# Small steps of the first batch, low parts and the store of a transformer layer's kernel moved between engines, with all five orders rewritten

## The chip, the cores and the metric

The kernel runs on one core of one Trainium2 chip. The metric is the device time of one execution in microseconds. The kernel before was timed three times: 338.31, 338.74 and 339.48 us, median 338.74 us. A profiled execution of it took 339.31 us, of which 336.6 us lie in the span that the profile shows.

The core has five engines: PE (TensorE, matrix products and transposes into eight PSUM banks), DVE (VectorE), ACT (ScalarE), POOL (GpSimd) and SP (SyncE, which here only issues DMAs). Each runs its own list of instructions in order and waits on semaphores.

## The reference

A decoder layer on four sequences (batches) of 256 tokens with 256 features, in float32:

```python
x = x + attn(layernorm(x))             # 16 heads of 16, 4 key/value heads, rotary positions, causal
x = x + cross(layernorm(x), ctx_2048)  # 16 heads of 16 over a context of 256 rows
x = x + ffn(layernorm(x))              # 8 experts of width 176, top 2, and a shared expert of width 352

# attn
qkv = x @ w_attn; q, k rotated; probs = softmax(q k^T / 4, causal); y = (probs v) @ w_proj
return y / sqrt(mean(y*y) + 1e-6) * norm_w
# cross
q = rms_norm(x @ q_w.T + q_b) * norm_q_w;  k = rms_norm(ctx @ k_img_w.T + k_img_b) * norm_k_img_w
return softmax(q k^T / 4) (ctx @ v_img_w.T + v_img_b) @ o_w.T + o_b
# ffn
scores = softmax(x @ gate.T); combine = the two largest of 8
y = sum over experts e of combine[e] * (silu(x @ gate_e) * (x @ up_e)) @ down_e, plus the shared expert
```

## The kernel before

**The work.** The four batches run one behind the other through three stages, self attention ("self_..."), cross attention ("x_...") and feed forward (F, A, M, D), and the order overlaps them: while batch 0 is in feed forward, batch 1 is in cross attention and batch 2 in self attention. A step is written `name number . batch`: `self_s12.1` is the score product of head 12 of batch 1.

**Exact products.** TensorE multiplies float32 values that are split in two: a high part (ACT casts to the reduced format) and a low part (the rest, a subtraction). A product is three matmuls, high by high, low by high, high by low (`product`, L1063 in the profile). So each weight piece goes through three hands: SP loads it to one of two staging buffers, ACT writes the high part, POOL the low part (`W0.0` to `W19.0`, L719), and only then may SP load the piece after the next. Queries and keys are cut into three bf16 parts: `q_hi`, `k_hi` on ACT (L626), `q_rest`, `k_rest` on POOL (L508), `q_mid`, `k_mid` on ACT (L634), `q_low`, `k_low` on POOL (L516).

**The opening.** Batch 0's x and the first weight (w_attn) are loaded; layer norm (ln0s statistics, ln0n the normalised xn on DVE), a transpose on PE (ln0_T), its high and low parts, `qkv0.0` and `qkv1.0` on PE, the rotation on DVE (two products, L851 and L853) and POOL (their sum, L724, `rotated`), the cut into parts, and a transpose of the parts by PE (`self_T`, `self_Tk`).

**Attention.** A first product per head finds each query's largest score: PE `self_m` or `x_m`, then a row maximum on DVE (L904 self, L906 cross). POOL cuts the negated maxima into three parts (`self_neg`, `x_neg`), PE turns them (`self_nm`, `x_nm`), DVE copies them out and SP writes them by a small DMA (L541) into three rows of the query operand. Then the scores come out of PE with the maximum taken off (`self_s`, `x_s`), ACT takes the exponential (L654), PE multiplies by the values (`self_v`, `x_v`, L1205). To the residual of the self attention lead: `self_d`, `self_o` (DVE: denominators, tokens), `self_y` (transpose), `self_proj` (PE; a sum of squares on ACT; a scaling on DVE, L949) and `self_add` (DVE, L955). Then come ln1s, ln1n, ln1_T, xq (the query product of the cross attention, bias on DVE in L882), its cut, and `x_m0.0`.

**Feed forward.** 14 chunks of 128 columns. Position 0 is the shared expert's last part with the router's logits, positions 1 and 2 are the other chunks of the shared expert, positions 3 to 13 the 11 expert chunks (`CHUNKS`, L161). For each: F (PE, 12 matmuls, L1063), tanh (ACT, L676), two products (DVE, L1027 and L1032), for an expert's chunk M (POOL, times the token's weight, L765), A high (ACT, L690), A low (POOL, L759), D (PE, 6 matmuls into one bank, L1281). At the end DVE adds the sum to x (L1036) and SP stores the batch.

**What sets the order.** A table written into the kernel, PLAN, lists the steps of each engine, and the engine runs them in that order. BANKS gives the PSUM bank of every group of products in PE's order, and a product waits until the bank's last user is done. WARM is the number of filler matmuls at `warm0`, `warm1`, ...: products of 128x512 into a bank that nobody reads, placed where PE would stand idle.

## Time and profile before

| | |
|---|---|
| median of three runs | 338.74 us |
| profiled execution | 339.31 us |
| its span | 336.6 us, granted clock 0.995 of full speed on average |
| PE busy | 317.5 us (94%), fillers among it |
| DVE busy | 241.8 us (72%) |
| ACT busy | 193.2 us (57%) |
| POOL busy | 187.2 us (56%) |
| chain that ended last | PE 66%, DVE 16%, POOL 8%, issue 5%, ACT 3%, DMA 2% |

The page cuts the span into 40 slices and gives the busy share of each in tenths. PE's row reads 6999789897999999899999999999999999999993: nearly full from the middle on, with gaps in the first half and at the end. DVE's row is 9 in many of the early slices. A busy share is an average; what matters is where PE had to wait and for whom. "Idle before, releaser" in a row of the timeline says just that.

### The profile page before, as it was taken

The page shows a single profiled execution, that of the slowest core. Times are in us where ns is not written, and L with a number is a line of the kernel's source. Part 1 is how long each engine was busy: PE and PEld are TensorE (multiplying, and loading weights), DVE is VectorE, ACT ScalarE, POOL GpSimd, SP SyncE. Part 2 cuts the span into 40 slices and gives each one's busy share as a digit, 9 for nine tenths or more (in the row PEclk, how much of TensorE's full clock was granted, in tenths as well). Part 3 has the DMA queues.
Part 4 walks back from the last instruction along what each step waited for, and adds up shares of the span by engine and source line. Part 5 has one row for each costly group of instructions (what it writes and reads, how often), then busy time and mean ns, then how long its engine had stood idle before and what let it go on. Part 6 is the DMA issues. An engine that isn't in the chain of part 4 may idle for free.

```text
span 336.6 us, 8098 instructions
## 1 busy us (share of the span) xinstructions
PE 317.5 (94%) x2945; PEld 264.0 (78%) x2946; DVE 241.8 (72%) x645; ACT 193.2 (57%) x434; POOL 187.2 (56%) x328
## 2 busy tenths in 40 slices
PE   6999789897999999899999999999999999999993
PEld 2578557564567788577988999789998889999993
DVE  5489499569949979995977899845996737455431
ACT  2554973787594497376558754675337644453441
POOL 5776789939657534304635684443245326554663
PEclk9999999999899999999999999999999999999999
DMA  7423268245331404005410201112200000000000
GB/s 259 143 64 100 75 175 187 80 121 144 95 83 46 94 35 64 2 5 64 95 35 2 64 2 35 36 31 64 62 4 4 33 2 0 2 2 32 3 0 31
DMA packets 40587, 19.99 MB, mean 59 GB/s; under 512 B 33004, under 2 KB 38860, under 8 KB 40548
## 3 DMA queue, kind: packets, MB, share of 16 engines
q1 hardware_dynamic: 39072, 17.35, 20.7%
q10 hardware_dynamic: 1476, 2.14, 1.8%
q8 instruction: 23, 0.38, 0.5%
q14 instruction: 16, 0.13, 0.1%
HBM read 10.37 MB, written 1.05 MB: 34 GB/s over the span
## 4 chain that ended last, share of the span: by engine, by line
PE 66%; DVE 16%; POOL 8%; issue 5%; ACT 3%; DMA 2%; POOLq 0%; DVEq 0%; ACTq 0%
PE bank L1063 27%; PE bank L1281 10%; PE bank L1205 7%; DVE mx L904 5%; PE bank L1145 3%; DVE mx L906 3%; PE bank L1086 2%; PE bank L1120 2%; PE bank L1182 2%; PE bank L1183 2%; DVE xn L829 2%; PE bank L1176 2%; PE bank L1268 2%; PE bank L1292 1%; PE bank L1178 1%
## 5 line engine op out<-in xcount | busy, mean ns | idle before, releaser
L654 ACT ACTIVATE prob<-bank 128x384 f32<-128x384 f32 (+1 forms) x128 | 62.0, 552 | 20.1 <-PE bank L1183 9.8
L759 POOL TENSOR_TENSOR act_l<-stage,act_h 128x256 fp32r<-128x256 f32 (+1 forms) x56 | 41.1, 738 | 36.1 <-ACT act_h L690 36.1
L765 POOL TENSOR_TENSOR stage<-stage 128x256 f32<-128x256 f32 x44 | 32.5, 739 | 25.4 <-DVE stage L1032 19.6
L1027 DVE SCALAR_TENSOR_TENSOR stage<-stage,bank 128x256 f32<-128x256 f32 (+1 forms) x56 | 23.2, 416 | 30.0 <-ACT stage L676 29.5
L906 DVE TENSOR_REDUCE mx<-bank 128x2 f32<-128x512 f32 x64 | 40.7, 679 | 1.2 <-PE bank L1145 1.2
L690 ACT CAST act_h<-stage 128x256 fp32r<-128x256 f32 (+1 forms) x56 | 22.6, 407 | 28.0 <-POOL stage L765 13.3
L676 ACT ACTIVATE stage<-bank 128x256 f32<-128x256 f32 (+1 forms) x56 | 21.5, 387 | 28.8 <-PE bank L1063 14.5
L1281 PE MATMUL bank<-wd_h,act_h 128*128 128x256 f32 (+1 forms) x112 | 33.9, 303 | 1.8 <-POOL act_l L759 1.8
L904 DVE TENSOR_REDUCE mx<-bank 128x3 f32<-128x384 f32 x64 | 31.9, 550 | 4.6 <-PE bank L1135 4.5
L1063 PE MATMUL bank<-fT_h,wg_h 128*128 128x256 f32 (+1 forms) x112 | 33.9, 303 | 0.2 <-DVE mx L906 0.2
L1281 PE MATMUL bank<-wd_l,act_h 128*128 128x256 f32 (+1 forms) x112 | 31.6, 282 | 0.0
L1281 PE MATMUL bank<-wd_h,act_l 128*128 128x256 f32 (+1 forms) x112 | 31.5, 282 | 0.0
L1063 PE MATMUL bank<-fT_l,wg_h 128*128 128x256 f32 (+1 forms) x112 | 31.4, 280 | 0.0
L1063 PE MATMUL bank<-fT_h,wg_l 128*128 128x256 f32 (+1 forms) x112 | 31.4, 280 | 0.0
L1063 PE MATMUL bank<-fT_h,wu_l 128*128 128x256 f32 (+1 forms) x112 | 31.3, 280 | 0.0
L1063 PE MATMUL bank<-fT_h,wu_h 128*128 128x256 f32 (+1 forms) x112 | 31.3, 279 | 0.0
L1063 PE MATMUL bank<-fT_l,wu_h 128*128 128x256 f32 (+1 forms) x112 | 31.2, 279 | 0.0
L1281 PEld LDWEIGHTS bank<-wd_h,act_h 128*128 128x128 f32 (+1 forms) x112 | 21.1, 189 | 3.6 <-ACT act_h L690 2.5
L1032 DVE SCALAR_TENSOR_TENSOR stage<-stage,bank 128x256 f32<-128x256 f32 (+1 forms) x56 | 23.0, 414 | 1.1
L500 DVE COPY oT<-bank 128x256 f32<-128x256 f32 x32 | 13.4, 419 | 13.4 <-PE bank L1205 12.9
L1063 PEld LDWEIGHTS bank<-fT_h,wg_h 128*128 128x128 f32 (+1 forms) x112 | 20.9, 187 | 1.3 <-issue 0.6
L1145 PE MATMUL bank<-KT_x,QT 96*128 96x256 bf16 x128 | 20.3, 280 | 1.3 <-DVE mx L906 1.0
(190 smaller groups left out, 986.4 us busy)
## 6 DMA issues: line engine op xcount, KB each, us to landing
stage<-in_wg SPq DMA_DIRECT2D x4, 442.0 KB, 4.2
stage<-in_wu SPq DMA_DIRECT2D x4, 440.0 KB, 3.4
stage<-in_wd SPq DMA_DIRECT2D x4, 384.0 KB, 3.1
x_res<-in_x SPq DMA_DIRECT2D x4, 256.0 KB, 7.7
rot<-in_ctxT ACTq DMA_DIRECT2D x4, 256.0 KB, 2.7
out<-x_res SPq DMA_DIRECT2D x4, 256.0 KB, 2.2
rows<-in_rows ACTq DMA_DIRECT2D x1, 896.0 KB, 7.0
stage<-in_w_attn SPq DMA_DIRECT2D x1, 384.0 KB, 3.7
```

Source lines behind the costliest of these rows:

```text
L654: A.activation(prob[:, prob_turn[kind + "_s", b, h], 0:width], banks[kind + "_s", b, h][:, 0:width], ACT.Exp, scale=HD ** -0.5)\
L690: A.copy(act_p[0][0:r, m % 2], act[0:r, m % 2]).then_inc(ah_ready.sem, 1)
L759: L.tensor_tensor(act_p[1][0:r, m % 2], act[0:r, m % 2], act_p[0][0:r, m % 2], ALU.subtract).then_inc(al_ready.sem, 1)
L765: L.tensor_tensor(act[:, n % 2], act[:, n % 2], cb[:, c // 2 % 2, c % 2 * S:(c % 2 + 1) * S], ALU.mult).then_inc(fc_ready.sem, 1)
L904: ins = V.tensor_reduce(mx[:, :, h], ps[:, 0:3 * P].rearrange("p (b k) -> p b k", k=P), AX.X, ALU.max)
L906: ins = V.tensor_reduce(mx[:, 0:TT, h], two(ps[:]), AX.X, ALU.max)
L1027: V.scalar_tensor_tensor(part, part, 1.0, g, ALU.add, ALU.mult).then_inc(fa_ready.sem, 1)
L1032: V.scalar_tensor_tensor(part, part, 0.5, u, ALU.mult, ALU.mult).then_inc(fb_ready.sem, 1)
L1063: ins = e.matmul(out, lhs[i][:, c, lcols], rhs[j][:, c, rcols], start=n == 0, stop=n == len(todo) - 1, skip_group_check=True)
L1145: ins = e.matmul(banks["x_m", b, h][:, t * S:(t + 1) * S], QT[0:SW, h, tile(t)], KT_x[0:SW, h, :], start=True, stop=True, skip_group_check ...
L1205: ins = e.matmul(o, v, p, start=kt == 0, stop=kt == TT - 1, skip_group_check=True, tile_position=(0, VW * j))
L1281: ins = e.matmul(two(Y[:])[:, t], act_p[ai][0:r, m % 2, tile(t)], wd[wi][0:r, c, :], start=m == 0 and t == 0 and i == 0, stop=m == NCH - 1 ...
```

## The change

The edits, and a new order of the whole:

- The low part of the first weight (`W0.0`) is computed on DVE, and in batch 0 so are the rotation's sum (`rot`), `q_rest` and `q_low`. k's steps stay on POOL, later batches' too.
- Batch 0's context goes to another buffer (`oT`, free at that time) and is loaded in the opening; in the kernel before it goes into the rotation's buffer (`rot2`) and waits until the rotation is done. The first copy into `oT` now waits for the context's low part (`cl_ready`).
- The pieces of the weights come in the order w_attn, k_img, v_img, w_proj, q, o in place of w_attn, w_proj, q, k_img, v_img, o.
- ACT has a one-element copy ahead of its list.
- The last two low parts of the last batch (`A12.3`, `A13.3`) are on DVE.
- One chunk of the shared expert goes to the last position.
- The last addition and the store go by halves of 128 tokens.
- PLAN, BANKS and WARM are new throughout. WARM was (12, 8, 23, 12, 15, 8), 78 fillers, and is (12, 7, 21, 5, 5, 3, 2, 6, 2, 2, 12), 77.

```diff
-CHUNKS = [NCH - 1] + list(range(NEC, NCH - 1)) + list(range(NEC))
+CHUNKS = [NCH - 1] + list(range(NEC, NCH - 2)) + list(range(NEC)) + [NCH - 2]
...
+        def context_of(b):
+            return ctxT if b else oT[:, 0:KC]
...
+        def weight_low(e, engine):
+            def step(b, n):
+                e.wait_ge(wh_ready, n + 1)
+                if n:
+                    e.wait_ge(wl_ready, n)
+                w = pieces[n][1].shape[2]
+                for cols in (slice(0, w // 2), slice(w // 2, w)):
+                    ins = engine.tensor_tensor(pieces[n][2][:, :, cols], staged(n)[:, :, cols], pieces[n][1][:, :, cols], ALU.subtract)
+                ins.then_inc(wl_ready, 1)
+            return step
...
+        def rotated(e, engine):
+            def step(b, t):
+                e.wait_ge(*rope_parts(b, t + 1))
+                engine.tensor_tensor(rot[:, t], rot[:, t], rot2[:, t], ALU.add).then_inc(rot_ready.sem, 1)
+            return step
...
+        def act_low(e, engine):
+            def step(b, m):
+                r = P if CHUNKS[m] < NCH - 1 else FLAST
+                e.wait_ge(*ah_ready(b, m + 1))
+                if m:
+                    e.wait_ge(*al_ready(b, m))
+                engine.tensor_tensor(act_p[1][0:r, m % 2], act[0:r, m % 2], act_p[0][0:r, m % 2], ALU.subtract).then_inc(al_ready.sem, 1)
+            return step
...
             def store(b):
-                sp.wait_ge(*x3_ready(b, 1))
-                sp.dma_start(out_v[b], x[:, b]).then_inc(out_done.sem, 16)
+                for t in range(TT):
+                    sp.wait_ge(*x3_ready(b, t + 1))
+                    sp.dma_start(out_v[b][:, t], x[:, b, t]).then_inc(out_done.sem, 16)
...
             def load_context(b):
-                e.wait_ge(*rot_ready(b, TT))
-                e.dma_start(ctxT, a["ctxT"][b]).then_inc(ctx_loaded.sem, 16)
+                if b:
+                    e.wait_ge(*rot_ready(b, TT))
+                e.dma_start(context_of(b), a["ctxT"][b]).then_inc(ctx_loaded.sem, 16)
...
+            e.wait_ge(warm_ready, 1)
+            A.copy(small[:, 7:8], prob[:, 0, 0:1])
...
             def ffn_add(b):
                 e.wait_ge(*down_done(b, NCH))
-                V.tensor_tensor(x[:, b], two(Y[:]), x[:, b], ALU.add).then_inc(x3_ready.sem, 1)
+                for t in range(TT):
+                    V.tensor_tensor(x[:, b, t], two(Y[:])[:, t], x[:, b, t], ALU.add).then_inc(x3_ready.sem, 1)
...
     "scalar": """
-        rope.0 masks.0 rows.0 router.0 W0.0 ln0_T.0 W1.0 q_hi0.0 k_hi0.0 q_hi1.0 k_hi1.0 q_mid0.0 k_mid0.0 q_mid1.0 k_mid1.0 ctx_load.0 W2.0 self_T1.0
+        rope.0 masks.0 ctx_load.0 rows.0 router.0 W0.0 ln0_T.0 ctx.0 q_hi0.0 k_hi0.0 q_hi1.0 q_mid0.0 k_mid0.0 q_mid1.0 k_hi1.0 k_mid1.0 self_T1.0
```

**Three places in the order.** First DVE in the opening. This is DVE's list of the kernel before, from the first layer norm to the statistics of batch 1 (BN_STATS); xn is the normalised x, xT_l its transposed low part, rot the rotated queries and keys:

```order
L829 TENSOR_SCALAR xn<-x_res,mv,rstd 128x256 x2
L837 TENSOR_TENSOR xT_l<-bank,xT_h 128x512
L851 TENSOR_TENSOR rot<-bank,rope_c 128x320
L853 TENSOR_TENSOR rot<-bank,rope_s 128x160 x2
L856 COPY V_s<-bank 128x4x16
L851 TENSOR_TENSOR rot<-bank,rope_c 128x320
L853 TENSOR_TENSOR rot<-bank,rope_s 128x160 x2
L856 COPY V_s<-bank 128x4x16
L1039 MEMSET V_x 128x32
L1041 TENSOR_TENSOR rows<-rows 128x256
L816 BN_STATS bn<-x_res 128x6 x2
```

And DVE's list of the changed kernel from the same step on, with the rotation of the second tile left out:

```order
L850 TENSOR_SCALAR xn<-x_res,mv,rstd 128x256 x2
L534 TENSOR_TENSOR wqkv_l<-stage,wqkv_h 128x2x192 x2
L858 TENSOR_TENSOR xT_l<-bank,xT_h 128x512
...
L877 COPY V_s<-bank 128x4x16
L541 TENSOR_TENSOR rot<-rot 128x320
...
L877 COPY V_s<-bank 128x4x16
L541 TENSOR_TENSOR rot<-rot 128x320
L515 TENSOR_TENSOR rot<-rot,stack 128x256 x2
L523 TENSOR_TENSOR stack<-rot,stack 128x16x16
```

The first weight's low part (L534), two sums of the rotation (L541), two rests (L515) and two low parts (L523) have come onto DVE; the statistics of batch 1 stand ahead of the rotation.

Second, DVE from batch 1's row maxima in the self attention (mx) to batch 0's residual (x_res). The kernel before:

```order
L829 TENSOR_SCALAR xn<-x_res,mv,rstd 128x256 x2
L816 BN_STATS bn<-x_res 128x6 x2
...
L941 TENSOR_TENSOR xT_l<-bank,xT_h 128x512
L904 TENSOR_REDUCE mx<-bank 128x3 x3
L911 TENSOR_TENSOR mx<-mx 128x8
L851 TENSOR_TENSOR rot<-bank,rope_c 128x320
...
L856 COPY V_s<-bank 128x4x16
L917 CAST mT<-bank 24x256
L949 SCALAR_TENSOR_TENSOR kr<-bank,rrms,rows 128x256 x2
L955 TENSOR_TENSOR x_res<-kr,x_res 128x512
```

And the changed kernel, from batch 1's last row maxima on; the first mT row is the maxima of its heads 0 to 7, the second those of heads 8 to 15:

```order
L938 CAST mT<-bank 24x256
L925 TENSOR_REDUCE mx<-bank 128x3 x4
L932 TENSOR_TENSOR mx<-mx 128x8
L850 TENSOR_SCALAR xn<-x_res,mv,rstd 128x256 x2
L837 BN_STATS bn<-x_res 128x6 x2
L828 MEMSET small 128x1
L841 BN_AGGR mv<-bn 128x2 x2
L938 CAST mT<-bank 24x256
L858 TENSOR_TENSOR xT_l<-bank,xT_h 128x512
L970 SCALAR_TENSOR_TENSOR kr<-bank,rrms,rows 128x256 x2
L976 TENSOR_TENSOR x_res<-kr,x_res 128x512
L837 BN_STATS bn<-x_res 128x6 x2
```

The normalising of batch 2 and the statistics of batch 3 have moved behind all of batch 1's maxima; the rotation of batch 2 (two blocks of L872, L874 and L877) has moved behind batch 0's residual and its statistics; the first mT copy stands eight maxima further ahead.

Third, the end of POOL's list, where M is `stage<-stage` and A low is `act_l<-stage,act_h`. The kernel before:

```order
L765 TENSOR_TENSOR stage<-stage 128x256
L759 TENSOR_TENSOR act_l<-stage,act_h 128x256
L765 TENSOR_TENSOR stage<-stage 128x256
L759 TENSOR_TENSOR act_l<-stage,act_h 128x256
L765 TENSOR_TENSOR stage<-stage 128x256
L759 TENSOR_TENSOR act_l<-stage,act_h 128x256
L279 UNCONDITIONAL_BRANCH
```

And the changed kernel:

```order
L550 TENSOR_TENSOR act_l<-stage,act_h 128x256 x2
L786 TENSOR_TENSOR stage<-stage 128x256 x2
L550 TENSOR_TENSOR act_l<-stage,act_h 128x256 x2
L786 TENSOR_TENSOR stage<-stage 128x256
L279 UNCONDITIONAL_BRANCH
```

Where M and A low took turns, two M now stand ahead of two A low, and the last two A low are gone (they are DVE's, just ahead of its last two additions).

## Rows read from the trace of the kernel before

**Rows 1.** by stage: length, busy us of PE, PEld, DVE, ACT, POOL, clock, DMA, GB/s

```profile
17.49:42.07 24.58, 22.67 (x258) 18.66 (x259) 19.31 (x49) 15.99 (x35) 17.68 (x36) 1.00 0.27 79
42.07:60.44 18.37, 15.77 (x127) 11.42 (x123) 17.94 (x44) 9.52 (x19) 16.56 (x24) 1.00 0.71 187
60.44:77.47 17.03, 15.83 (x174) 10.64 (x175) 9.27 (x23) 14.48 (x35) 10.60 (x19) 1.00 0.36 99
77.47:88.11 10.64, 8.70 (x50) 4.45 (x48) 10.64 (x21) 5.36 (x8) 10.34 (x17) 0.84 0.28 81
88.11:150.00 61.89, 58.95 (x606) 45.26 (x604) 53.62 (x142) 41.79 (x91) 27.95 (x58) 1.00 0.25 57
150.00:320.00 170.00, 169.97 (x1593) 155.75 (x1591) 117.43 (x334) 93.64 (x222) 84.33 (x141) 1.00 0.13 28
320.00:336.60 16.60, 11.46 (x94) 10.90 (x92) 4.90 (x11) 5.01 (x13) 8.36 (x12) 1.00 0.05 16
```

**Rows 2.** timeline of the opening: start, us, engine, line, instruction, idle before and releaser

```profile
6.08 1.48 DVE L829 TENSOR_SCALAR xn<-x_res,mv,rstd 128x256 f32<-128x256 f32 x2 [1.19 <-POOL rstd L735]
6.42 2.00 POOL L719 TENSOR_TENSOR wqkv_l<-stage,wqkv_h 128x384 fp32r<-128x384 f32 x2 [0.38 <-ACT wqkv_h L577]
12.19 2.11 POOL L724 TENSOR_TENSOR rot<-rot 128x320 f32<-128x320 f32 x2 [0.44 <-DVE rot L853]
17.49 0.65 PE L1120 MATMUL bank<-identb,stack 128*96 128x128 bf16 x8 [0.42 <-POOL stack L516]
20.20 0.72 DVE L829 TENSOR_SCALAR xn<-x_res,mv,rstd 128x256 f32<-128x256 f32 x2
21.66 1.27 POOL L728 TENSOR_TENSOR cT_l<-rot,cT_h 128x512 fp32r<-128x512 f32 x1 [1.38 <-ACT cT_h L601]
```

**Rows 3.** timeline of ACT from 30 to 44 us, first and last

```profile
31.34 2.03 ACT L654 ACTIVATE prob<-bank 128x384 f32<-128x384 f32 x5
41.84 1.29 ACT L654 ACTIVATE prob<-bank 128x384 f32<-128x384 f32 x3
```

**Rows 4.** timeline of DVE from batch 1's maxima to batch 0's cross attention

```profile
43.94 1.88 DVE L829 TENSOR_SCALAR xn<-x_res,mv,rstd 128x256 f32<-128x256 f32 x2
46.68 0.39 DVE L500 COPY oT<-bank 128x256 f32<-128x256 f32 x1
56.15 0.48 DVE L851 TENSOR_TENSOR rot<-bank,rope_c 128x320 f32<-128x320 f32 x1
58.14 0.40 DVE L917 CAST mT<-bank 24x256 bf16<-24x256 f32 x1
59.36 1.08 DVE L955 TENSOR_TENSOR x_res<-kr,x_res 128x512 f32<-128x512 f32 x1
68.10 0.69 DVE L882 TENSOR_TENSOR kr<-bank,rows 128x512 f32<-128x512 f32 x1 [1.95 <-PE bank L1063]
72.44 0.42 DVE L508 TENSOR_TENSOR kr<-kr,stack 128x256 f32<-128x256 f32 x1
77.47 6.67 DVE L906 TENSOR_REDUCE mx<-bank 128x2 f32<-128x512 f32 x11
```

**Rows 5.** PE's fillers ahead of batch 0's cross scores, and the clock then

```profile
85.03 3.08 PE L1292 MATMUL bank<-identb 128*128 128x512 bf16 x8
84.00:85.00 1.00, 1.00 (x6) 0.53 (x5) 1.00 (x4) 0.52 (x2) 1.00 (x3) 0.51 0.03 9
```

**Rows 6.** timeline of the end: PE, POOL, ACT and DVE

```profile
330.34 0.35 PE L1281 MATMUL bank<-wd_h,act_h 128*128 128x256 f32 x1 [0.77 <-POOL act_l L759]
332.26 0.36 PE L1281 MATMUL bank<-wd_h,act_h 128*128 128x256 f32 x1 [0.99 <-POOL act_l L759]
330.15 0.73 POOL L765 TENSOR_TENSOR stage<-stage 128x256 f32<-128x256 f32 x1
330.92 0.41 ACT L690 CAST act_h<-stage 128x256 fp32r<-128x256 f32 x1 [1.52 <-POOL stage L765]
333.25 0.69 DVE L1036 TENSOR_TENSOR x_res<-bank,x_res 128x512 f32<-128x512 f32 x1 [3.61 <-PE bank L1281]
```

More of the change, by code:

```diff
@@ L153 @@
+WARM = (12, 7, 21, 5, 5, 3, 2, 6, 2, 2, 12,)
 WARM_FIRST = 3
@@ L794, in _ @@
             program("gpsimd", {
-                "W": weight, "ctx": context_low, "qkv": rotated, "ln0s": ln(0), "ln1s": ln(1), "ln2s": ln(2), "bias": o_bias,
+                "W": weight_low(e, L), "ctx": context_low, "qkv": rotated(e, L), "ln0s": ln(0), "ln1s": ln(1), "ln2s": ln(2), "bias": o_bias,
                 "q_rest": rest("q", e, L), "k_rest": rest("k", e, L), "ck_rest": rest("ck", e, L),
```

238 lines of the change are left out of this document (113 added, 125 removed).

## The prediction

> **What bounds the kernel now.** I read the page first, then the busy time by stage, then each engine's timeline in the stages where PE is not full. The reader is to see in the stages [rows 1] that the program has three parts. From 150 to 320 us PE is busy 169.97 of 170.00 us: no wait of another engine costs anything there, and work moved about inside it is free. Ahead of 88.11 us, where batch 0's cross scores begin, PE stands idle for 1.91 + 2.60 + 1.20 + 1.94 = 7.7 us of 70.6, and runs fillers besides, which are no work. From 88 to 150 it is idle for 2.94 us. After 320 us it is busy for 11.46 of 16.60. PE's real work doesn't change (the new order has 77 fillers for 78), so the time falls by what the first and the last part get shorter, and by nothing else.
>
> In the first part PE waits for chains, not for one engine. DVE is busy for 17.94 of 18.37 us from 42 to 60 us and for all of 77 to 88, and for only 9.27 of 17.03 between [rows 1]: it is the bound in two stages and waits itself in the third, where batch 0's latency (projection, norm, query, cut) is the path.
>
> **The opening.** Before, POOL computes the first weight's low part at 6.42 for 2.00 us, and beside it DVE's normalising of two tiles takes 1.48 us; at 20.20, with POOL idle, the same two take 0.72 [rows 2]. With that low part on DVE behind the normalising, the transposes start 1.48 - 0.72 = 0.76 us sooner. The low part itself, two pieces of 128x384 on DVE, costs about 1.0 us by the row of 128x256 at 0.42 [rows 4] (bounds 0.84 and 2.0, the second what POOL takes); DVE is idle there until ACT has the high part of x, so I charge nothing for it. If ACT is late (its queue now issues the context's load and makes a copy first), the cover goes and up to 0.8 comes back. The rotation's sums take POOL 2.11 us for two from 12.19 [rows 2]; on DVE about 0.5 each, and behind the first tile DVE goes on with the second. The last sum comes perhaps 0.2 us sooner beyond the 0.76. The two `q_rest` and the two `q_low` go at 0.42 each, less than on POOL, but ACT's casts lie between. I expect the first transpose of parts at about 16.2 for 17.49 [rows 2], 1.3 us sooner, and batch 0's maxima 0.8 to 1.2 us sooner.
>
> That gain I do not count. Behind the maxima ACT is the bound: from the first exponential at 31.34 to the last at 41.84 + 1.29 it hardly stops [rows 3]. In the new order it starts this row of work with three casts of batch 1 (`q_hi0.1`, `k_hi0.1`, `q_hi1.1`), which wait for batch 1's rotation, and has the squares of `ctx_k.0` and a copy inside it. Adding its steps in the new order I get the exponential of head 12 at about 41.5, and so batch 1's first maxima at about 42.0 on DVE; before it is 42.07. Credit 0, bounds 0 to 1.2.
>
> **The middle.** Here lies the first term. From batch 1's first maxima on, DVE before has the normalising of batch 2 and the statistics of batch 3 in front (43.94 to 46.68, 2.74 us), and then the rotation of batch 2 (56.15 to 58.14, 1.99 us), before it reaches batch 0's residual, which ends at 59.36 + 1.08 = 60.44, 18.4 us after 42.07 [rows 4]. In the new order the rotation stands behind the residual, and the copy of batch 1's maxima for heads 0 to 7 eight maxima sooner, so that its scores no longer wait for the rotation. Adding DVE's steps by their durations gives the residual 15.0 us after the first maxima: 3.4 sooner. Of that about 0.7 goes again, as `self_v3.0` must wait for ACT's last exponential, and by the bias of the cross query (68.10 before [rows 4]) 3.3 or a little less is left, since the rotation's first tile now stands between statistics and normalising, under POOL's square root. From there to the first cross maximum ACT has more in front of the cut than before: the last exponentials of batch 1, a weight's high part and two small casts. I count 1 us lost on it, so the cross maxima start 2.3 us sooner than 77.47 [rows 4]. The path from there to the scores is the same: 16 maxima, three parts, one small DMA. So the scores start at about 85.8 for 88.11. Bounds: 0 (ACT's casts eat it all) and 3.4.
>
> **The fillers.** Ahead of those scores stand 8 fillers before and 12 now. The 8 took 3.08 us, 0.385 each, where the granted clock was 0.51, the lower level, 1.2 GHz [rows 5]; PE had waited for DVE's maxima before, at 8.70 busy of 10.64 [rows 1]. The fillers hold the scores back if they last longer than the small DMA. In the new order one maximum more stands ahead of the copy (+0.6), and one product fewer behind the turned maxima. So 12 fillers, at 0.385 = 4.6 us, end about when the DMA lands. I charge 0; bounds 0 and 4 x 0.385 = 1.5 us.
>
> **From 88 to 320.** The same work by another order. I leave PE's idle 2.94 us from 88 to 150 as it is [rows 1]; bounds 1.5 us either way.
>
> **The end.** This is the surest term. Before, POOL takes turns, M and A low, and ACT's A high lies between them: the row at 330.15 (0.73) and 330.92 (0.41) show one such turn [rows 6], and after PE's last full stretch it waits 0.77 us before position 12 (330.34) and 0.99 before position 13 (332.26), 1.76 in all [rows 6]. In the new order the last position needs no M, and its A low is on DVE. Counted from the end of its F: tanh to 0.5, two products to 1.4, DVE's A low of position 12 to 1.85 (0.42 [rows 4]) and beside it ACT's A high of position 13 (0.41 [rows 6]), its A low to 2.3, then D. Meanwhile PE has D of positions 10 and 11, at 0.7 us each (six matmuls at 0.11, a little over the mean of the 1593 in 170 us [rows 1]), which end at 1.4, and position 12's D can start at about 1.9: a wait of 0.5. It ends at 2.6, when position 13's A low is there. Gain 1.3; bounds 0.7 (one wait more on DVE or POOL) and 1.76.
>
> The addition takes 0.69 us, and from its end at 333.94 to the span's end 2.66 us go by with the store [rows 6]. In halves, the second addition ends at the same time, and its store moves half the bytes while the first is under way. Two issues on SP follow one another in under 0.4 us each. Gain 0.3, bounds -0.2 and 0.7.
>
> **The sum.** 0 - 2.3 + 0 + 0 - 1.3 - 0.3 = -3.9 us. The profiled execution took 339.31 (span 336.6 and 2.7 around it), which becomes 335.4. The median of the runs is 338.74, 0.57 below it; there I expect 334.8. Its own range by the bounds that I hold likely is 332.8 to 336.3.
>
> **A rule against the moves.** Where DVE reads two operands in SBUF beside a POOL instruction, the trace shows it held up: DVE's residual of 128x512 took 1.08 us at 59.36, while POOL was at work, where the addition from PSUM at the end took 0.69 [rows 4, 6]. The Trainium skill (SBUF — State Buffer, section SBUF: two separate sides) says that the two engines share a pair of ports and that the one that comes first keeps it for its whole instruction. By that rule the new steps on DVE (rotation sum, rests, low parts) can each wait for a POOL instruction; the row agrees. The longest POOL instruction that the new opening puts beside them is the context's low part, 1.27 us at 21.66 before [rows 2]. It would cost the opening up to 1.3 us, which is as much as the opening gains, and which ACT's stretch at 31 to 43 covers. So the rule changes the opening and not the sum; it is one way to the "no change" case only together with others.
>
> **The rivals.**
> - *Tail only.* The middle's gain is lost in ACT's queue: all casts, exponentials, high parts of weights and squares are ACT's, and it is 14.48 of 17.03 us busy from 60 to 77 [rows 1]. For it: the chain there passes ACT four times. Against: DVE's idle time in the same stage is 7.8 us, so the chain has room. Then 338.74 - 1.6 = 337.1.
> - *All comes through.* The opening's 1.2 holds (ACT starts sooner), and the middle yields 3.4: 338.74 - 1.2 - 3.4 - 1.6 = 332.5.
> - *No change.* The saturated part starts sooner but with other gaps: PE idle from 88 to 150 grows from 2.94 to 5 or so, with the tail only partly won: 338.7, from 337.7 to 339.8.
> - *Slower: the lower clock.* In the new order PE has less to do among the cross maxima of batch 0 (no `self_o` of batch 1 between them), with more, smaller groups of fillers before. If the clock falls some microseconds sooner and stays at 1.2 GHz until the scores are out, the 12 fillers take 1.5 us more than the 8 took (above), and about 4 us of real work (the last maxima, the first scores and values) takes twice its time. That is 5.5 us on a gain of 3.9: 340.3, up to 343. It decides from 5 us of added time. Against it: before, the fall came in the same stage and ended by 88 us.
>
> **How the numbers follow.** Forecast (332.8 to 336.7) 0.52; all through 0.10; tail only 0.15; no change 0.11; slower 0.12. A measurement of this kernel can tell about 0.3%, 1.0 us, from no change. So faster 0.77, same 0.11, slower 0.12. The range reaches from 331.5, beyond the best case, to 339.0, which takes in the tail-only case and half of no change, and leaves out the slow one.
>
> **What would show it.** Transposes of xn 0.7 us sooner, with DVE's L850 at 0.7 for two. First transpose of parts near 16.2. Batch 1's first self maximum near 42, batch 0's residual 15 us later, the first cross maximum (L927) near 75.2, the first cross score near 85.8 after fillers that end with the DMA. PE full from 150 us on. In the end gaps of PE near 0.5 us in sum after the last F, and no POOL instruction in the last 3 us. It is wrong if the cross scores start no sooner than 88, if the clock row shows the lower level outside 82 to 87 us, or if PE's idle time from 88 to 150 us is over 4.5.

## The result, and the profile after

The change made the kernel slower: a median of 348.47 us (347.34 to 350.17, 4 runs) against 339.11 us (338.31 to 340.96, 4 runs of the kernel before on the same chip), a ratio of 1.027, 95% interval 1.021 to 1.033. The forecast was 334.8 us, in a range of 331.5 to 339.0, and faster than before: the value, the range and the direction were all missed. The profiled execution took 347.34 us, its span 345.4.

The page after, first the engines, then TensorE and its clock in 40 slices of 8.6 us:

```profile
PE 320.7 (93%) x2945; PEld 265.7 (77%) x2945; DVE 248.9 (72%) x659; ACT 194.0 (56%) x435; POOL 181.7 (53%) x318
PE   8999969786899899699999999999999999999995
PEclk9999998999899999999999999999999999999999
```

By stage, with the columns of [rows 1]. The first three cuts are the same events as before (batch 1's first maxima, batch 0's first cross maxima, its cross scores); 155 and 330 us are only near the old 150 and 320:

```profile
42.69:82.31 39.62, 30.62 (x289) 22.67 (x288) 29.25 (x73) 23.61 (x50) 28.84 (x42) 0.96 0.60 131
82.31:93.50 11.19, 9.45 (x50) 4.54 (x49) 11.19 (x21) 6.25 (x12) 9.23 (x18) 0.85 0.46 123
93.50:155.00 61.50, 55.76 (x570) 43.15 (x568) 49.06 (x138) 39.66 (x90) 26.73 (x56) 1.00 0.31 52
155.00:330.00 175.00, 173.50 (x1618) 157.05 (x1617) 121.18 (x335) 95.28 (x222) 86.04 (x140) 1.00 0.14 26
330.00:345.40 15.40, 11.73 (x98) 11.35 (x96) 6.53 (x16) 4.64 (x12) 6.56 (x9) 0.97 0.05 18
```

PE's idle time in these is 9.00, 1.74, 5.74, 1.50 and 3.67 us. Before it was 3.80 (two rows together), 1.94, 2.94, 0.03 and 5.14 [rows 1]. The middle lost 5.2 us, the stretch behind the cross scores 2.8, the part that had been full 1.5, and the end won 1.5. So the loss has two places that the forecast did not have. The page shows a further part: over the whole span PE is idle for 24.7 us where it was 19.1, which is 5.6 of the 8.8 us that the span grew. The other 3.2 us are busy time, 320.7 for 317.5, on the same products. An estimate from the mean clocks (0.989 of 345.4 us, 0.995 of 336.6) puts about 2 us of it down to the lower clock; the rest I did not break down. From the timelines of PE, DVE, POOL and SyncE (the columns of [rows 2]; an edit shifts the line numbers, so the same step has another L in another kernel), and the clock of one stretch:

```profile
49.30 0.28 PE L1155 MATMUL bank<-mask_q,identb 128*128 128x256 bf16 x1 [3.19 <-DMA QT<-stack]
54.72 0.41 DVE L938 CAST mT<-bank 24x256 bf16<-24x256 f32 x1 [1.70 <-PE bank L1181]
61.09 1.69 DVE L976 TENSOR_TENSOR x_res<-kr,x_res 128x512 f32<-128x512 f32 x1
65.07 2.17 DVE L850 TENSOR_SCALAR xn<-x_res,mv,rstd 128x256 f32<-128x256 f32 x2
64.86 2.23 POOL L534 TENSOR_TENSOR wu_l<-stage,wu_h 128x440 fp32r<-128x440 f32 x2
82.31 1.89 DVE L927 TENSOR_REDUCE mx<-bank 128x2 f32<-128x512 f32 x3
138.80 3.17 SPq L597 DMA_TRANSPOSE QT<-stack  x2
144.46 1.48 PE L1167 MATMUL bank<-KT_x,QT 96*128 96x256 bf16 x12 [1.47 <-DMA QT<-stack]
```

```profile
51.00:54.00 3.00, 3.00 (x17) 2.88 (x16) 1.50 (x3) 1.82 (x3) 2.17 (x2) 0.50 0.00 0
```

The reader is to see a chain. PE stands 3.19 us before batch 1's head maxima 8, for a transposing DMA. Right behind that wait its clock is at 0.50, the level of 1.2 GHz. Batch 0's residual ends at 62.78, 20.1 us after batch 1's first maxima (forecast 15.0, before 18.4), and batch 0's first cross maximum starts at 82.31 (forecast 75.2, before 77.47). The last two rows are the second place: again a transposing DMA, and again PE waits for it.

Why the transfer behind the 3.19 us is late shows in SyncE's queue (start, us that the issue took), after and before:

```profile
38.49 0.35 SPq L569 DMA_DIRECT2D stage<-in_wg  x1
40.20 1.35 SPq L597 DMA_TRANSPOSE QT<-stack  x1
41.60 0.59 SPq L569 DMA_DIRECT2D stage<-in_wg  x1
42.23 1.28 SPq L597 DMA_TRANSPOSE QT<-stack  x1
```

```profile
39.91 2.70 SPq L563 DMA_TRANSPOSE QT<-stack  x2
43.48 2.54 SPq L536 DMA_DIRECT2D stage<-in_wg  x2
```

Before, batch 1's two transposing DMAs (`self_D1.1`, `self_D3.1`) are issued together. After, the load of the weight piece W8 stands between them, with its 442 KB and its wait for the low half of W6. The later issue is the smaller part of the delay. The second of the two is issued at 42.23 for 41.30, 0.9 us later, and it lands 7.0 us after its issue where it was 4.3 before, 2.7 us more, while W8's 442 KB are under way.

### The profile page after: what moved, and what is told of

It is laid out like the page before. It is cut to its first block, busy times and chain, and to the rows that moved or that the text cites. A ratio compares the mean times of both kernels' runs of the same rounds, so it can differ in the third digit from the quotient of the medians.

```text
span 345.4 us, 8178 instructions
## 1 busy us (share of the span) xinstructions
PE 320.7 (93%) x2945; PEld 265.7 (77%) x2945; DVE 248.9 (72%) x659; ACT 194.0 (56%) x435; POOL 181.7 (53%) x318
## 4 chain that ended last, share of the span: by engine, by line
PE 68%; DVE 20%; DMA 4%; POOL 3%; ACT 3%; issue 2%; SPq 0%; DVEq 0%; ACTq 0%; POOLq 0%
PE bank L1085 27%; PE bank L1303 11%; PE bank L1227 7%; DVE mx L927 5%; DMA QT<-stack 4%; PE bank L1314 3%; DVE mx L925 3%; DVE xn L850 3%; PE bank L1142 2%; PE bank L1167 2%; PE bank L1108 2%; PE bank L1204 2%; PE bank L1205 2%; PE bank L1198 1%; PE bank L1290 1%
## 5 line engine op out<-in xcount | busy, mean ns | idle before, releaser
L689 ACT ACTIVATE prob<-bank 128x384 f32<-128x384 f32 (+1 forms) x128 | 61.1, 556 | 19.2 <-PE bank L1227 8.4
L550 POOL TENSOR_TENSOR act_l<-stage,act_h 128x256 fp32r<-128x256 f32 (+1 forms) x54 | 40.3, 746 | 38.4 <-ACT act_h L725 36.2
L786 POOL TENSOR_TENSOR stage<-stage 128x256 f32<-128x256 f32 x44 | 32.6, 743 | 32.5 <-DVE stage L1053 19.1
L927 DVE TENSOR_REDUCE mx<-bank 128x2 f32<-128x512 f32 x64 | 39.9, 681 | 2.0 <-PE bank L1167 2.0
L1167 PE MATMUL bank<-KT_x,QT 96*128 96x256 bf16 x128 | 19.2, 276 | 3.2 <-DMA QT<-stack 1.7
```

The source lines that it names most:

```text
L550: engine.tensor_tensor(act_p[1][0:r, m % 2], act[0:r, m % 2], act_p[0][0:r, m % 2], ALU.subtract).then_inc(al_ready.sem, 1)
L689: A.activation(prob[:, prob_turn[kind + "_s", b, h], 0:width], banks[kind + "_s", b, h][:, 0:width], ACT.Exp, scale=HD ** -0.5)\
L786: L.tensor_tensor(act[:, n % 2], act[:, n % 2], cb[:, c // 2 % 2, c % 2 * S:(c % 2 + 1) * S], ALU.mult).then_inc(fc_ready.sem, 1)
L927: ins = V.tensor_reduce(mx[:, 0:TT, h], two(ps[:]), AX.X, ALU.max)
L1167: ins = e.matmul(banks["x_m", b, h][:, t * S:(t + 1) * S], QT[0:SW, h, tile(t)], KT_x[0:SW, h, :], start=True, stop=True, skip_group_check ...
```

## The experiments

Each ran in turns with the kernel before, whose own median lay between 338.52 and 339.98 us from group to group, so the ratio (95% interval) is what to compare. Where a difference of two ratios is given in microseconds below, it is taken of 339 us.

| run | what it is | median us | ratio |
|---|---|---|---|
| the change | | 348.47 | 1.027 (1.021 to 1.033) |
| e1 | its queue swapped back | 346.15 | 1.0185 (1.015 to 1.022) |
| e2 | before, W8 between | 341.58 | 1.0063 (1.004 to 1.009) |
| e3 | before + end | 339.40 | 1.0002 (0.998 to 1.003) |
| e4 | before + opening | 340.52 | 1.003 (1.001 to 1.006) |
| e6 | e1, three low halves moved | 346.94 | 1.024 (1.018 to 1.030) |
| e7 | e6, scores ahead of maxima | 347.19 | 1.023 (1.018 to 1.028) |
| e8 | e3, D10, D11 earlier | 339.96 | 1.002 (0.999 to 1.006) |
| e9 | before + opening + end of e8 | 342.63 | 1.009 (1.006 to 1.012) |
| e10 | e1, stretch cleared | 350.25 | 1.032 (1.029 to 1.036) |
| e11 | e1 to 95 us, then before | 340.14 | 1.0008 (0.999 to 1.003) |
| e12 | before to 95 us, then new | 346.78 | 1.022 (1.019 to 1.026) |
| e13 | before + lows, halves | 338.78 | 0.998 (0.996 to 1.001) |
| e14 | e1 to 200 us, then before | 350.13 | 1.029 (1.026 to 1.033) |
| e18 | e11 + lows, halves | 338.51 | 0.998 (0.996 to 1.001) |
| e20 | e11 with the change's queue | 344.08 | 1.013 (1.010 to 1.017) |
| e21 | e18, one low half moved | 337.66 | 0.9955 (0.993 to 0.998) |
| e22 | e18, two low halves moved | 338.51 | 0.998 (0.996 to 1.001) |

**The queue (e1, e2).** Edits of the order on SyncE alone, in the changed kernel and, reversed, in the kernel before:

```diff
- ... W7.0 self_D1.1 W8.0 self_D3.1 W9.0 ...
+ ... W7.0 self_D1.1 self_D3.1 W8.0 W9.0 ...
```

> The changed kernel (348.5 us) with one swap in SyncE's queue: batch 1's second transposing DMA self_D3.1 stands ahead of the weight load W8 as it did in the kernel before, and not behind it. Queue theory (W8 has to wait for the low half of W6, and whatever SyncE holds behind it waits too): D3.1 is issued at about 40.5 instead of 42.23 and moves its packets before W8's, it lands by 46 instead of 49.3, batch 1's head maxima 8 to 11 no longer wait (3.19 us at 49.30 go), TensorE's clock does not fall at 51, and the cross maxima of batch 0 start at 78 to 79.5 instead of 82.31: 344.5 to 346 us. Clock theory (the five small filler groups are what loses the time, whatever the queue does): at most 1 us of it comes back, 347.5 to 348.5. Contention theory (VectorE steps held up by GpSimd): the residual of batch 0 still takes 1.7 us and the time stays within 1 us of 348.5.

> The kernel before (339.1 us) with the one reverse swap: W8 moved between self_D1.1 and self_D3.1 in SyncE's queue, nothing else. Queue theory: W8 waits there for the low half of W6 until about 43.4, so D3.1 is issued at 43.5 to 44 instead of 41 and lands near 49 instead of 45.6; batch 1's head maxima 8 to 11 come 3 us later and the cross maxima start 2 to 3.5 us later: 341 to 342.5 us. Clock or contention theory: the swap alone costs under 0.5 us, 338.8 to 339.6.

Measured: e1 takes 346.15, 2.3 us under the change by the medians and 2.9 by the ratios; e2 takes 341.58 beside 339.98, 1.6 us over the kernel before. Both go the way the queue theory said, e1 a little short of its 344.5 to 346. PE's waits in e1, and the clock of a stretch near 144 us:

```profile
47.39 0.28 PE L1155 MATMUL bank<-mask_q,identb 128*128 128x256 bf16 x1 [1.24 <-DMA QT<-stack]
63.79 0.66 PE L1108 MATMUL bank<-ident,xn 128*128 128x128 f32 x4 [1.46 <-DVE xn L850]
76.03 0.65 PE L1142 MATMUL bank<-identb,stack_k 128*96 128x128 bf16 x8 [1.23 <-POOL stack_k L523]
```

```profile
140.00:148.00 8.00, 6.92 (x37) 4.91 (x36) 6.95 (x16) 3.82 (x7) 2.01 (x6) 0.57 0.02 4
```

The 3.19 us became 1.24 and the cross maxima start at 79.27. The 1.24 are left since the second transfer still takes 5.7 us to land. A load of 442 KB is issued just ahead of the two in both new queues (38.49 in the change), where SyncE in the kernel before issues none between 36 us and the two; that this load is what slows them is not shown. The lower clock did not go, as the expectation had it: it moved from 51 to 65.6 us, and a second stretch stands from 140.7 to 147.5. And 1.85% is still lost, so the order W8 and `self_D3.1` is a part of the cause and not the cause.

**Which stretch (e11, e12, e20, e14).** The orders of the two kernels can be joined where on every engine the same set of steps is behind. e11 joins at about 95 us: ahead of it e1, behind it each engine's order, the chunks and the whole store of the kernel before. e12 is the reverse, e20 is e11 with the change's own queue, e14 joins at about 200 us. The shape of the edit, for TensorE in e11:

```diff
  ... (as in e1, up to) self_m2.2 x_v2.0
- self_m3.2 self_m4.2 ... (the change's order)
+ self_m3.2 self_m4.2 ... (the kernel before's order)
```

> The kernel of the swapped queue up to about 95 us (its opening and its order till batch 1's second context product), and from there on every engine's order, the chunks and the whole store of the kernel before. If the loss behind 95 us (TensorE's waits of 1.14 us at 138.75 and 1.08 at 141.38, and the lower clock from 140.7 to 147.5, where the kernel before has 0.39 and 0.30 at most and no lower clock) comes of the order there: 342 to 343.5 us, 2.5 to 4 us under the swapped queue. If it is the late start of batch 1 and 2 that no order behind it cures: 345 to 346.

> The reverse: the kernel before up to about 95 us, and from there on every engine's order, the chunks, the last low parts and the halved store of the changed kernel. If the order behind 95 us costs by itself, as its waits near 140 say: the kernel before (339 to 340 us) plus 2 to 4 us, 341.5 to 344, with the same waits near 140. If it only cost because it began late: 338.5 to 340.5.

> The new opening and middle as the changed kernel has them, with its own queue (W8 between the two transposing DMAs of batch 1), up to about 95 us, and the old order from there on. It completes a square: swapped queue and old rest 340.1, swapped queue and new rest 346.2, the changed kernel itself 348.5. If the queue costs by itself what it cost the changed kernel (2.3 us) and the kernel before (1.6 to 2.1): 341.7 to 342.5, with batch 1's head maxima 8 waiting some 3 us near 49. If it needs the new rest to cost: 340 to 340.7.

> The kernel of the swapped queue up to about 200 us (batch 2's cross maxima; batch 0 in the changed kernel's order of chunks), and from there on the order, the chunks and the whole store of the kernel before. With the old order from 95 us on it took 340.1 us, with the new order throughout 346.2. If the 6 us lie between 95 and 200 us (the waits near 139 to 142 and the lower clock behind them): 345.5 to 347. If they lie behind 200 us (chunks of batches 1 to 3, TensorE's small waits at 259 and 312): 340 to 341.5. In between, it is shared out by that.

Measured: 340.14, 346.78, 344.08 and 350.13. Each lies outside the range that I gave it: e11 lost less than I expected, the other three more. e11 and e20 make a square with e1 and the change:

| | order before behind 95 us | new order behind 95 us |
|---|---|---|
| queue swapped back | 1.0008, 340.14 us (e11) | 1.0185, 346.15 us (e1) |
| the change's queue | 1.0134, 344.08 us (e20) | 1.0272, 348.47 us (the change) |

The new order behind 95 us costs 1.8% (6.0 us) in the upper row and 1.4% (4.7) in the lower; the queue costs 1.3% (4.3) in the left column and 0.9% (2.9) in the right. The interval of the change is 0.6% either way, so the lower row and the right column are the less certain. e20 went beyond its forecast of 341.7 to 342.5: the queue stands by itself and costs more than I had put on it. What is left, the new opening and middle with the queue put right, costs 0.3 us (e11). The profiles of e20 and of the change are the same up to batch 0's cross scores (both wait 3.18 and 3.19 us at 49.3), which makes the rest plain to compare. By stage, the change and e20 from 104.8 to 150 us, then e12 from 102 to 150 and two of its waits:

```profile
104.80:150.00 45.20, 39.65 (x388) 31.58 (x389) 41.74 (x121) 25.35 (x59) 17.82 (x39) 1.00 0.29 48
```

```profile
104.80:150.00 45.20, 43.12 (x431) 34.83 (x430) 42.53 (x112) 27.40 (x64) 20.67 (x45) 1.00 0.24 50
```

```profile
102.00:150.00 48.00, 40.69 (x398) 32.45 (x402) 43.28 (x122) 26.25 (x61) 20.00 (x43) 1.00 0.23 53
```

```profile
107.75 0.28 PE L1138 MATMUL bank<-mask_q,identb 128*128 128x256 bf16 x1 [2.37 <-DMA QT<-stack]
142.35 0.66 PE L1222 MATMUL bank<-ident,oT 128*128 128x128 f32 x4 [1.14 <-DVE oT L499]
```

PE is idle for 5.55 us with the new order and for 2.08 with the old one behind the same beginning, and for 7.31 with the new order behind the old beginning. Of e12's, 2.37 us are another wait for a transposing DMA, of batch 2. It stands at the seam, and in the new queue W19 stands ahead of these DMAs; I did not separate the two. The wait of 1.14 us near 140 is the same in e12, in the change and in e1, whatever lay ahead of it, so it belongs to the new order. So do two shorter ones, which stand in e12 and in the change alike: 0.83 us for DVE's `xn` (at 119.27 in the change) and 0.46 behind it for a self maximum. Idle time is not all: e1's page has 321.7 us of busy PE and e11's 317.7 for the same products, at mean clocks of 0.980 and 0.995.

e14 says less than I wanted of it. Its seam alone costs 2.59 us at 212.10 and 0.88 at 213.36, both for DVE's maxima, with the lower clock behind them, so its time can't show what lies behind 200 us. Its rows can: PE is idle for 5.4 us from 90.6 to 150 and for 0.03 behind 215. In the change 1.3 us of idle time do lie between 200 and 330, 0.77 of them at 312.54 for `act_l`, a wait that e3 below has too.

**The wait near 142 (e7).** Batch 1's turned cross queries go where heads 8 to 15 of batch 2's queries lie, so they wait for batch 2's last scores, which the new order puts among the maxima that need them. The edit, on TensorE:

```diff
- x_m0.1 x_m1.1 x_m2.1 self_s13.2 x_m3.1 self_v2.2 ... x_m7.1 self_s14.2 self_s15.2
+ self_s13.2 self_v2.2 self_s14.2 self_s15.2 x_m0.1 x_m1.1 x_m2.1 x_m3.1 ... x_m7.1
```

> The kernel of the three moved low halves with TensorE's order changed at one place, near 130 to 145 us: the last three scores of batch 2 (self_s13, 14, 15) and its values 2 stand ahead of batch 1's cross maxima, as in the kernel before, and not among them. The transposing DMAs of batch 1's cross queries write where the heads 8 to 15 of batch 2's queries lie, so they may start only behind self_s15. Queue theory: with the scores ahead they start some 4 us sooner, the wait of 1.47 us (and 1.1 before it) ahead of batch 1's cross maxima 8 goes and the clock does not fall near 141: 1.5 to 4 us less than the kernel of the three moved halves. If ScalarE's exponentials or the values hold the scores back anyway, TensorE only waits at another place: within 0.7 us of it.

347.19 beside 346.94: no gain, by its second clause. The wait for the DMA is gone, one of 1.81 us stands ahead of the maxima in its place, and the 1.14 us for `oT` is still there with 1.20:

```profile
136.78 0.81 PE L1164 MATMUL bank<-KT_x,QT 96*128 96x256 bf16 x6 [1.81 <-DVE oT L504]
140.97 0.66 PE L1236 MATMUL bank<-ident,oT 128*128 128x128 f32 x4 [1.20 <-DVE oT L504]
```

What I hold to be behind all of them is that batch 2's last exponential stands at 138.9 in the change and at 126.7 before, while the cross maxima that follow begin only 3 us later than before (134.89 and 131.84). That an order which finishes those scores in time would cure it is argued from this and from e11, not shown by an edit of its own.

**VectorE beside GpSimd (e6, e10, e21, e22).** These moved the low halves of weights on GpSimd away from the chain of batch 0. e6, an edit of e1:

```diff
- ln1s.0 W10.0 bias.0 qkv0.2 qkv1.2 k_rest0.2 W11.0 xq.0 k_low0.2 k_rest1.2 W12.0 k_low1.2
+ ln1s.0 bias.0 W10.0 qkv0.2 qkv1.2 k_rest0.2 xq.0 W11.0 k_low0.2 k_rest1.2 k_low1.2 W12.0
```

e10 moved W11 to W14 behind `ctx_k.1` too, with their casts on ScalarE and their loads. e21 has only W10 moved, e22 W10 and W12, both on the version e18 below.

> The kernel of the swapped queue (346.2 us) with three low halves of weights moved behind what the chain of batch 0 needs on GpSimd: W10's behind the bias of batch 0, W11's behind the norm of the cross queries, W12's behind batch 2's last key part. There the profile showed VectorE's normalization of batch 0 at 61.56 with 2.17 us for two where 0.74 stood in the kernel before, all beside W10's low half (GpSimd 61.36, 2.23), VectorE's wait of 1.49 us for the norm behind W11's, and TensorE's wait of 1.23 us at 76.03 for stack_k behind W12's. Contention theory: the two normalizations take 0.8 us again, the cross maxima start 1.5 to 2.8 us sooner than 79.27: 343.5 to 345 us. If those are covered by something else (the context's transposing DMAs, ScalarE): the cross maxima start within 0.5 us of 79.27 and the time stays at 345.7 to 346.3.

> The kernel of the swapped queue (346.2 us) with the weights' steps taken out of the stretch in which batch 0's cross queries are made (57 to 80 us): on GpSimd W10's low half stands behind the bias of batch 0 and W11's to W14's behind the norm of the cross keys, on ScalarE the high halves W12 to W16 behind the cross parts, in SyncE's queue W13 and W14 behind the two transposing DMAs of the cross queries. In the run with the three moved low halves the two normalizations took 0.73 us instead of 2.17, but the next step on VectorE with both operands in SBUF (kr by the norm, 69.89) took 2.33 us for two beside W11's low half (GpSimd 69.82, 2.25) where 0.70 stood, and the gain was gone. Contention theory: with no low half beside them all of these take their short times, the cross maxima start at 76.5 to 78 instead of 79.27, the wait of 1.08 us for the turned queries at 82.21 goes: 343.5 to 345 us. If the chain hangs on ScalarE's exponentials and casts or on TensorE's order instead: 79 to 80, and 345.7 to 347.

> The best version so far (new opening and middle, swapped queue, old rest, last low parts on VectorE, stores in halves: 338.5 us) with one low half moved on GpSimd: W10's stands behind the bias of batch 0. There VectorE's two normalizations take 2.18 us beside it (GpSimd 61.02, 2.24) where 0.73 stood once it was moved. W11's stays ahead of the norm of the cross queries, so that nothing with two SBUF operands runs beside it. Contention theory: TensorE's wait for the normalization goes from 1.4 to 0.3 us, the cross maxima start 0.8 to 1.4 us sooner than 78.97, and the time is 337.1 to 337.8. If the norm behind W11's low half takes the gain again: 338.3 to 338.8.

> The same with W12's low half also moved, behind batch 2's last key part, for which TensorE waits 1.07 us ahead of the cross queries' transposes (stack_k). If that wait counts: another 0.3 to 1 us sooner than with one moved, 336.5 to 337.5. If the cross queries' own low parts are as late, which VectorE makes beside W12's (1.04 and 0.52 us where 0.42 stands): no difference to one moved, within 0.3 us.

In e6 the two normalizations take 0.73 us, and the next step that meets a low half takes the time instead. The cross maxima start at 80.03 for e1's 79.27, and its 346.94 meets neither of its clauses:

```profile
61.37 0.73 DVE L850 TENSOR_SCALAR xn<-x_res,mv,rstd 128x256 f32<-128x256 f32 x2
69.89 2.33 DVE L910 TENSOR_SCALAR kr<-kr,rrms 128x256 f32<-128x256 f32 x2 [2.44 <-POOL rrms L779]
69.82 2.25 POOL L534 TENSOR_TENSOR wu_l<-stage,wu_h 128x440 fp32r<-128x440 f32 x2
77.14 1.07 PE L1142 MATMUL bank<-identb,stack 128*96 128x128 bf16 x12 [2.99 <-DVE stack L523]
```

Two steps of VectorE, 0.73 us together when nothing holds them up, last as long as the POOL instructions beside them. The Trainium skill (SBUF — State Buffer, section SBUF: two separate sides) says of the port pair that the two engines share that whichever comes first has it for its whole instruction and the other blocks. The trace agrees: beside a low half 2.17 us at 65.07 in the change and 2.33 at 69.89 here, without one 0.73 at 61.37.

e10 shows that a part of the middle's gain was there to be had: its cross maxima start at 76.31, a little sooner than its forecast (76.5 to 78), while its time, 350.25, missed both clauses. From there to the last exponential of the cross attention it loses nearly 7 us against e1 (105.95 for 102.12), and the moved steps now stand in the cross attention: PE waits 2.55 us at 84.78 for POOL's `mp` and 2.61 at 101.62 for an exponential. e21 moved the one low half that meets the normalizations and nothing else. Its cross maxima start at 78.48 for 78.97 in e18 and the first exponential on its cross scores at 88.77 for 90.31. It is the only run whose interval lies below the kernel before: 337.66 against 338.52, ratio 0.9955 (0.993 to 0.998). That it also beats e18, by 0.3%, is not shown by the times, as the two intervals overlap; the rows speak for it. e22 shows no further gain and lies 0.85 us above e21, more than either of its clauses allowed: PE's wait of 1.08 us for `stack_k` is gone, and its wait for VectorE's `stack` is 2.43 us at 76.41, where e21 has 0.82.

**The end (e3, e8, e13, e18).** e3 is the kernel before with the change's end: batch 3 in the new order of chunks, A12.3 and A13.3 on VectorE, stores in halves. e8 moves two steps in it, on TensorE:

```diff
- D8.2 D9.2 F0.3 F1.3 gl.3 F2.3 D10.2 D11.2 D12.2 cpt.3
+ D8.2 D9.2 F0.3 D10.2 D11.2 F1.3 gl.3 F2.3 D12.2 cpt.3
```

> The kernel before with the end of the change alone: batch 3 takes the changed kernel's order of chunks (the shared chunk without a routing weight last), its last two low parts on VectorE, the store of every batch in halves, and from batch 2's last gate chunk on each engine's order is the changed kernel's; all before that is as it was. If the end is worth what was forecast (the waits of TensorE ahead of the last chunks fall from 1.76 to about 0.5 us, the store ends 0.3 us sooner) the time is 337.3 to 337.8. If the end's gain is no more than the halved store: 338.7. If that order costs something at the router's steps at 310 to 314, where TensorE idled 0.85 us in the changed kernel: 338.2 to 339.

> The kernel of the end alone (339.4 us) with batch 2's D10 and D11 moved on TensorE from ahead of D12 to ahead of the second gate chunk of batch 3, as in the kernel before. In the profile of the end alone TensorE waited 0.54 us ahead of the last chunks where the kernel before waited 1.76, but 0.76 us at 304.93 for the low part of D12 (its buffer comes free only behind D10), 0.21 at 300.64 and 0.35 at 295.34. If that wait is where the end's gain went: it goes, and the time is 0.6 to 0.9 us below the end alone, 338.5 to 338.8. If it went elsewhere: within 0.3 us of the end alone.

e3 took 339.40, no gain. Its rows say where it went:

```profile
295.34 0.63 PE L1090 MATMUL bank<-ident,xn 128*128 128x128 f32 x4 [0.35 <-DVE stage L1035]
300.64 0.58 PE L1254 MATMUL bank<-ident,stage 104*128 104x8 f32 x4 [0.21 <-DVE stage L1035]
304.93 0.36 PE L1285 MATMUL bank<-wd_h,act_h 128*128 128x256 f32 x1 [0.77 <-POOL act_l L524]
333.01 0.36 PE L1285 MATMUL bank<-wd_h,act_h 128*128 128x256 f32 x1 [0.54 <-ACT act_h L698]
```

The last waits fall from 0.77 + 0.99 [rows 6] to 0.54, as forecast. But with the chunk without a weight last, the first weighted chunk comes one place sooner, so the router must be ready sooner: D10, D11 and D12 stand close, and 0.35 + 0.21 + 0.77 = 1.33 us is paid 30 us earlier, in a part that had been full. e8 didn't cure it (339.96, where it was to gain 0.6 to 0.9 or stay within 0.3): the wait for `act_l` fell to 0.42, but PE then waits 1.43 us at 306.77 for the router's `cp`. e13 leaves the chunks as they were and keeps the two other edits:

```diff
  "vector":  ... Fa13.3 Fb13.3 A12.3 A13.3 y_out.3      (from "gpsimd")
+ for t in range(TT): sp.dma_start(out_v[b][:, t], x[:, b, t])
```

> The kernel before with two of the end's three edits: batch 3's last two low parts on VectorE and the stores in halves; its order of chunks and every other order stay. In the end alone the new order of chunks took 1.22 us off the last waits and gave 1.3 us back at 295 to 305 us. Without it nothing stands at 295 to 305, and of the waits of 0.77 and 0.99 us ahead of the last two chunks the low parts on VectorE (0.40 us instead of 0.74 on GpSimd, right behind the gate's last step) take 0.3 to 0.9: 0.3 to 1.1 us under the kernel before, ratio 0.997 to 0.999. If VectorE, which has the gates' products to do there, does them later than GpSimd would: no change.

> The version that might beat both: the new opening and middle with the swapped queue up to about 95 us, the order of the kernel before from there on (340.1 us), and of the end's three edits the two that cost nothing in the run without the order of chunks (338.8 us there, 0.6 us under the kernel before): the last two low parts on VectorE and the stores in halves. If the 0.6 us are real and add: 339.3 to 339.7, ratio 0.998 to 1.0. If they were chance: 340.0 to 340.3.

```profile
330.85 0.36 PE L1285 MATMUL bank<-wd_h,act_h 128*128 128x256 f32 x1 [0.56 <-DVE act_l L524]
332.34 0.36 PE L1285 MATMUL bank<-wd_h,act_h 128*128 128x256 f32 x1 [0.53 <-DVE act_l L524]
```

The waits are 1.09 for 1.76, and nothing is paid for it. e13 is 0.6 us and e18 0.4 us under their runs of the kernel before, each with an interval that touches no change.

**The opening (e4, e9).** The kernel before with the change's order up to batch 0's first scores, and the same with e8's end (e9).

> The kernel before with the opening of the change alone: each engine's order up to the first scores of batch 0 is the changed kernel's (first weight's low half, rotary sum, rest and low parts of batch 0 on VectorE, first context loaded at once, ScalarE's tables loaded ahead), the order behind it, the end and the whole store are the kernel's before. If the opening's 1.3 us are absorbed by ScalarE's stretch of exponentials (as forecast): 338.6 to 339.3. If they come through: 337.8. If the opening itself does harm later, by VectorE's steps held up by GpSimd or by moving the loads of batch 1 together (a rival for the loss): 341 or more.

> The opening and the end of the change with the kernel before's order between, and batch 2's D10 and D11 ahead of the second gate chunk: the version that might beat both. If the gains add up (end 0.7 to 1.2 us with the wait at 304.93 gone, opening 0): 338.2 to 339.2, and against the kernel before 0 to 0.5% faster. If the opening costs what it did alone (0.3%): 339.5 to 340.5.

340.52 and 342.63. Batch 0's maxima start at 20.10 in e4, but the first exponential on its scores at 33.10 where the change has 31.82: PE waits 2.35 us at 31.80 for VectorE's context values, which the seam leaves ahead of them. So e4 doesn't price the opening. e11 does, together with the middle: 0.3 us. e9 lies 2.1 us above the upper of its two ranges, and above what e4 and e8 cost together (0.9% for 0.3 and 0.2); why stays open.

## Why the prediction was wrong

**The step that was missing: SyncE's queue.** I took every engine's order for the middle and left out the queue of the DMAs, though the change puts W8 between two DMAs on which batch 1 hangs. "Adding DVE's steps by their durations" gave 15.0 us to the residual; PE stood 3.19 us in that stretch for one transfer. It cost about 2.9 us in the change (e1) and 4.3 with the old rest (e20), beside a gain of 2.3 that I had credited to the middle.

**The term that was mis-sized most: from 88 to 320.** "The same work by another order. I leave PE's idle 2.94 us as it is", bounds 1.5 either way. It was 5.74, and 1.50 in the part that had 0.03, and by runs the order behind 95 us cost 4.7 to 6.0 us (e20, e11). Most of its idle time lies ahead of 150 us, 3.5 us more than in e20; which waits of it would go with which edit stays open, as e7 moved them and cured none. I had the order of every engine before me and priced only the places in which I hoped for a gain. My own mark of failure, over 4.5 us idle, was right, and so was the rival "no change" in kind (other gaps), but it put about 2 us on them.

**A premise that failed.** "PE's real work doesn't change [...], so the time falls by what the first and the last part get shorter, and by nothing else." The products are the same, but PE was busy with them for 3.2 us longer, 320.7 for 317.5, in part at the lower clock. A new order can lengthen the work as well as the gaps, and the sum had no term for it.

**The middle, -2.3.** Not reached. The moved rotation and the earlier copy of the maxima did their part: in e11 the first exponential on batch 1's scores starts at 56.01 for 61.84 before. But the chain of batch 0 lost it all, and the cross maxima start at 79.07 for 77.47. Part of it is the port rule, which I had named for the opening and not for the middle: the residual took 1.69 us and not 1.08, the normalizations 2.17 and not 0.73. e21 won back 0.5 us of the start of the cross maxima by freeing the normalizations.

**The opening.** Nearly as forecast on its own: the two normalizations take 0.74, the first transposes of parts stand at 15.75 (forecast 16.2) and batch 0's maxima start 0.8 us sooner. Batch 1's first maxima stand at 42.69 (forecast 42.0, before 42.07), 0.6 us later than before, which the bounds of 0 to 1.2 left out. VectorE was held up there too: batch 1's two normalizations took 1.56 us at 18.53 beside a low half on POOL, for 0.72 before.

**The end, -1.3 and -0.3.** Right at the place, wrong in the sum. The waits fell to 0.55 in the change, and the span ends 2.3 us after the additions for 2.66. I didn't ask what the new order of chunks asks of the router, and that took 1.3 us back (e3).

**The fillers and the slow rival.** The charge of 0 for the fillers held: from the first cross maximum to the first cross score it took 10.9 us for 10.5. The lower clock came among the cross maxima as before (0.85 in that stage, before 0.84), which is no difference. Where it did differ, it came behind new waits: at 51 after the 3.19 us, and in e1 at 140.7 after the 1.14 us at 138.75, with the 1.08 at 141.38 inside it. The rival had the sign, by another mechanism, and its 340.3 to 343 (12%) still lies 5.5 us under the result. The clock fell behind the waits, so it is a part of the loss and not its beginning. The forecast's inner range stands in it twice, to 336.3 and to 336.7; neither reaches the result.

## What to carry to other kernels

When an order is written anew, read each queue that issues DMAs as an engine of its own, and for every transfer on a chain ask what waits in front of it. Price the stretches in which no gain is meant as well: in a part where PE is 100% busy a new order can only lose. And when a step is taken off the end, ask which step must now be ready sooner.

A loss that is spread over a rewritten order can be found by joining the two orders where the same steps are behind on every engine; two such joins and one swap gave the square above. A seam can cost some microseconds itself, so its waits have to be read before its time is believed.

## What the runs showed of the hardware

- TensorE's mean granted clock differs from run to run of one kernel, and the time follows it only in part. Among the 29 runs of the kernel before beside e1 to e4, the five with a mean clock of 0.995 took 338.37 to 339.80 us and the six at 0.983 to 0.987 took 339.89 to 341.47. But four runs at 0.991 took 338.48 to 338.55 and nine at 0.990 took 340.12 to 341.08, which so small a step of the clock does not explain. The change's four runs have 0.989, 0.980, 0.985 and 0.980; e1's profile had the level of 1.2 GHz in three stretches ahead of the end, and the kernel before's in one. A wait can so cost a second time, in work at the lower clock behind it: right behind the 3.19 us of the change, PE is busy for all of 51 to 54 us at a clock of 0.50.
- A VectorE step with its operands in SBUF lasted as long as the GpSimd instruction beside it: 2.17 and 2.33 us for two where 0.73 stands alone. Steps that read PSUM were not held up beside such an instruction: `kr<-bank,rows` took 0.68 us at 80.47 in the change, inside a low half that began at 80.41 and lasted 2.20, where it took 0.69 before.
- A transposing DMA from SBUF to SBUF on the chain landed 4.3 us after its issue in the kernel before, 5.7 in e1 and 7.0 in the change, where a 442 KB load was issued between it and its neighbour.
